# Later clip, roots and normalization in the third of four attention layers, and a new order of the visits between the scores

**Profiler page.** One profiled execution on the slowest core, in us unless ns is written; L12 is line 12 of the kernel. 1 busy time (PEld: TensorE's weight loads), 2 busy tenths in 40 slices (PEclk: granted clock), 3 DMA queues, 4 the chain that ended last, 5 costly groups with the idle time before them and its releaser, 6 DMA issues. The chain is left out here.

```text
span 4139.4 us, 57394 instructions
## 1 busy us (share of the span) xinstructions
PE 3822.6 (92%) x19776; PEld 2672.7 (65%) x19776; DVE 2255.0 (54%) x4755; ACT 1600.7 (39%) x2985; POOL 785.4 (19%) x439
## 2 busy tenths in 40 slices
PE   7999889999899998989999899998969999859996
PEld 2333378888788886878888788886833333246663
DVE  5777355555655555465555655556356666433331
ACT  2777633323332233133323332323216666624332
POOL 2121121111211112121111211103122333220000
PEclk8999899999999999999999999999979999979998
DMA  7776411011110101110110101101065565355663
GB/s 192 190 207 178 139 43 46 23 46 31 41 46 23 46 28 62 64 64 23 46 46 24 48 24 46 46 15 54 21 180 152 158 177 148 116 159 145 163 161 87
DMA packets 258444, 362.80 MB, mean 88 GB/s; under 512 B 28832, under 2 KB 138688, under 8 KB 257744
## 3 DMA queue, kind: packets, MB, share of 16 engines
q1 hardware_dynamic: 238704, 341.88, 29.7%
q10 hardware_dynamic: 19584, 18.88, 1.4%
HBM read 255.50 MB, written 105.17 MB: 87 GB/s over the span
## 5 line engine op out<-in xcount | busy, mean ns | idle before, releaser
L1395 DVE TENSOR_REDUCE l_nmax<-l_R 128x2 f32<-128x1024 f32 x512 | 608.8, 1220 | 279.6 <-PE l_R L1186 278.3
L2064 ACT ACTIVATE l_probs<-l_S,l_nmax 128x257 f32<-128x257 f32 x512 | 244.4, 477 | 1080.7 <-DVE l_nmax L2267 1078.4
L2159 POOL TENSOR_TENSOR l_w<-l_raw,l_w 128x1024 fp32r<-128x1024 f32 x128 | 306.3, 2395 | 1712.5 <-ACT l_w L2048 1712.5
L1305 ACT ACTIVATE l_pT<-l_R 128x1024 f32<-128x1024 f32 x512 | 509.6, 1025 | 180.5 <-PE l_R L1197 175.6
L2267 DVE TENSOR_REDUCE l_nmax<-l_S 128x1 f32<-128x257 f32 x512 | 214.4, 419 | 247.5 <-PE l_S L1897 244.4
L1897 PE MATMUL l_S<-l_k,l_q 128*128 128x257 f32 x1024 | 304.9, 379 | 2.6 <-DVE l_q L2249 2.6
L1508 PE MATMUL l_G<-l_w,l_ctx_hi 128*128 128x256 f32 x1024 | 306.2, 299 | 0.0
L1508 PE MATMUL l_G<-l_hid_hi,l_w 128*128 128x512 f32 x640 | 275.2, 430 | 23.0 <-DVE l_hid_lo L1716 23.0
L1510 PE MATMUL l_G<-l_w,l_ctx_lo 128*128 128x256 f32 x1024 | 289.0, 282 | 0.0
L1509 PE MATMUL l_G<-l_w,l_ctx_hi 128*128 128x256 f32 x1024 | 289.0, 282 | 0.0
L1186 PE MATMUL l_R<-l_ks,l_qs 48*128 48x512 f32 (+1 forms) x1024 | 234.2, 458 | 50.9 <-DMA l_ks<-l_parts 22.8
(11 more groups left out here) (223 smaller groups left out, 7816.5 us busy)
## 6 DMA issues: line engine op xcount, KB each, us to landing
l_parts<-l_hi SPq DMA_DIRECT2D x128, 256.0 KB, 4.1
l_qs<-l_parts SPq DMA_DIRECT2D x64, 384.0 KB
l_ks<-l_parts SPq DMA_DIRECT2D x64, 384.0 KB
l_parts<-l_lo SPq DMA_DIRECT2D x64, 256.0 KB, 5.6
l_o_rows<-l_oT SPq DMA_DIRECT2D x64, 256.0 KB, 7.8
l_raw<-in_L_xattn_wk_dram SPq DMA_DIRECT2D x32, 512.0 KB, 6.5
l_raw<-in_L_xattn_wv_dram SPq DMA_DIRECT2D x32, 512.0 KB
l_raw<-in_L_xattn_wq_dram SPq DMA_DIRECT2D x32, 512.0 KB, 5.6
```

Of the source, the lines that this page charges most:

```text
L1305: act.activation(pT[:, k % NP, :, :], ring[ring_at["E", n, u] % RING][:, :, :], ACT.Exp, scale=SCALE).then_inc(expd, 1)
L1395: dve.tensor_reduce(nmax[:, hp // 4, hp % 4, :, qt], ring[ring_at["S", n + 1, u] % RING][:, :, :], AX.X, ALU.max, negate=True)\
L2064: act.activation(probs[:, s % 4, :], S[s % 2][:, 0:KEYS], ACT.Exp, bias=nmax[:, s % 4:s % 4 + 1], accum_out=rsum[:, s % 4:s % 4 + 1]).then ...
L2159: pool.tensor_tensor(w[kind][1], r, w[kind][0].bitcast(F32), ALU.subtract).then_inc(w_lo[kind], 1)
```

**Old kernel.**

| what | value |
|---|---|
| time, median of 3 runs | 4135.31 us (4128.84 to 4138.53) |
| the profiled execution: its time, its span | 4141.21 us, 4139.4 us |
| mean granted TensorE clock of the span | 0.962 |
| busy over the span: TensorE, VectorE, ScalarE, GpSimd | 92%, 54%, 39%, 19% |
| a stretch inside the third layer, 3411 to 3476 us: TensorE, VectorE, ScalarE, GpSimd busy | 60.91, 42.79, 41.44, 19.63 of 65 us |
| the same stretch: granted TensorE clock, DMA share | 0.97, 0.59 |

**Reference program.**

```python
q = einsum('oc,bct->bot', Wq, x) + bq        # 16 heads of 16 channels, 512 positions
k = einsum('oc,bct->bot', Wk, kv) + bk
v = einsum('oc,bct->bot', Wv, kv) + bv
attn = softmax(where(kv_mask, einsum('bhqd,bhdk->bhqk', q * scale, k), -inf))
mean = einsum('bhqk,bhkd->bhqd', attn, v)
ex2  = einsum('bhqk,bhkd->bhqd', attn, v * v)
std  = sqrt(relu(ex2 - mean * mean))         # "clip" is the relu, one of the "roots" this sqrt
xn   = masked_instance_norm(x, mask)         # (x - mean_x) / sqrt(relu(var_x) + eps): the other root
out  = (xn * std + mean) * mask
```

**Modification.** Clip, roots and normalization move by three units each (six slots), and the visits between the scores of the third layer stand at other slots. The number of visits of each kind is the same; `k0` is no longer halved, `k1` and `v1` are. The orders of work on GpSimd and SyncE stay as they are.

```diff
     if l2:
-        VISITS = {1: "q0", 4: "O", 6: "m1 O", 9: "k0a", 10: "O O O O", 13: "O", 15: "O", 18: "O O", 21: "k0b O O", 24: "q1",
-                  26: "O", 29: "k1", 31: "O", 34: "O O", 37: "O", 39: "O", 42: "v0", 44: "O O", 47: "O O", 49: "m0 O O O O",
-                  52: "v1", 53: "O", 55: "O O", 58: "O", 60: "O", 62: "O"}
+        VISITS = {1: "O O", 4: "q0", 7: "O O", 10: "k0", 12: "O O m1", 14: "O", 16: "q1", 19: "O O O", 22: "O O O", 24: "k1a",
+                  26: "O", 29: "O", 31: "O", 34: "O O", 37: "O", 39: "O", 41: "k1b", 44: "O O", 47: "m0 O", 50: "O O O",
+                  53: "v0", 55: "O O O", 58: "v1a O", 59: "v1b", 61: "O", 62: "O"}
...
-                    if l2 and exists(n - 1) and u == 24:
+                    if l2 and exists(n - 1) and u == 27:
                         act.wait_ge(clipped, n)
                         act.activation(small[:, 7, :], small[:, 6, :], ACT.Sqrt, bias=eps[:, :]).then_inc(roots, 1)
                         act.activation(sq[:, :, :], sq[:, :, :], ACT.Sqrt).then_inc(roots, 1)
...
-                        if u == 21:
+                        if u == 24:
                             clip(n - 1)
-                        if u == 26:
+                        if u == 29:
                             normalize(n - 1)
```

**Effect.** Change in run time: +0.66%.

The changed kernel takes 4165.01 us (median of 4 runs, 4160.19 to 4167.23), the kernel before 4136.92 us beside it; the ratio is 1.0066, 95% interval 1.0049 to 1.0084. The profiled execution has a span of 4158.4 us, 19.0 us more than before. Busy times are nearly the same, as the page of the changed kernel shows; that does not speak against a loss, since the number of instructions is unchanged and the loss is in waits and in the speed of the products.

The account below looks back on a forecast made before the run. TensorE, working nearly all of a 69 us batch, was taken to bound the third layer. Clip and roots terms cancel; late maxima add 1 to 4 us in four batches, about 4 in each of the last two: 15 us slower, 4150 us (4122 to 4172).

Parts of the forecast that it names:

- The clip's wait: Third layer, TensorE behind the clip: k1's late split delays the variance, idle about 4.8 us a batch instead of 3.27.
- three weighings in slot 55: Third layer: should cover the roots on ScalarE, which cost TensorE 1.35 us; about 1.3 us saved a batch.
- The late store: SyncE's queue: store leaves about 6 us into the next batch, maxima land late; 1 to 4 us a batch in four batches.
- a fixed 28.8 us: SyncE's queue: stacking, sums and the second half's maxima behind the store went in 28.8 us after it.
- the last two batches: Third layer's end: late maxima have less work to cover them, about 4 us lost in each.
- The landing of the maxima: Second half's maxima land at 33 to 36 us of the batch; the turned scores want them at 32.4.
- The prediction's other side: SyncE's queue drains sooner, maxima land in time, clip and roots cease to stall: 35 us less, 4100 us; faster 0.2.
- half-speed products behind the clip: TensorE, third layer: some half-speed products follow the wait at the clip; no size given.

**Why the change made the kernel slower, and where the prediction was right and wrong.**

**The main cause.** The clip was moved later, but two pieces of work on which it and the next batch depend were moved later still. GpSimd splits the keys' second half, k1, before it joins the moments and forms the variance for the clip; with the last part of k1 in slot 41 instead of 29 the clip waits for GpSimd again. And the normalization, now behind the last half of v1 in slot 59, lets the output's store go out only in the next batch; SyncE's list holds the sums and the second half's maxima behind that store. Each was undone alone. With the end of k1 back in slot 31 and nothing else changed, the kernel took 4136.44 us, 0.9984 of the kernel before, where the change had 1.0066: some 34 us. With the normalization one unit earlier it took 4144.67 us, 1.0005 of the kernel before: some 25 us. With both undone it took 4110.6 us, 0.9925 of the kernel before: the two account for the whole loss, and they hid a gain of 0.75% in the rest of the new order.

**The clip's wait: right.** The prediction held that the late split of k1 delays the join and the variance, and put the idle time of TensorE behind the clip at about 4.8 us a batch instead of 3.27. The trace after shows 4.73 to 4.76 us in the four middle batches; before, the wait varied from 1.93 to 3.92 us there. It also held that three weighings in slot 55 would cover the roots: that wait fell from 9.4 to 0.6 us in all. In the four middle stretches the waits behind the clip rose from 11.7 to 19.0 us and the waits for the roots fell from 5.4 us to nothing, so the two nearly cancelled in idle time, as forecast, with 1.9 us left over. Small waits for a maximum elsewhere, 3.2 us in all, came on top and were not forecast.

**The late store: right in the middle batches, but sized too low.** The prediction held that the store slips into the next batch and that the maxima follow it after a fixed 28.8 us. In the four middle batches 28.2 to 29.6 us passed before and 26.9 to 29.0 after. The turned scores then waited 2.08, 2.87, 4.04 and 1.70 us for the maxima, 10.7 us together, where 1 to 4 us each was forecast and about 7 us went into the sum (15 us less the 8 us of the last two batches). The landing of the maxima, put at 33 to 36 us of the batch, does not follow from the prediction's own figures: a store at 6 us and 28.8 us behind it give 34.8 us for the issue, and from the issue to the turned scores that stood waiting for it another 2.3 to 2.5 us passed. The prediction's other side, that the list would drain sooner because the sums are ready earlier, came to 0.9 us on average and did not bring the maxima in time; with the normalization, and so the store, one unit earlier, the wait fell from 11.3 to 2.4 us over the layer.

**TensorE's clock: the term that was left out.** The prediction named half-speed products behind the clip but gave them no price, and it gave the new wait for the maxima only its idle time. In the four middle stretches, 277.0 us before and 300.6 after, 14.2 us of the 23.6 are idle time and 9.4 us are the same products running longer: TensorE was busy 267.6 instead of 258.2 us, at a granted clock of 0.92 to 0.95 instead of 0.95 to 0.98. After the 4.04 us wait eight weighing products took 3.63 us instead of 1.91. The value projections took 16.0 us before and 23.9 after for the same 64 products, since their first half, v0, now stands right behind the clip's wait; the weighings, which stood there before, went from 131.6 to 129.2 us. With both waits taken away the granted clock was 1.00 in all four stretches. The Trainium skill names two states of the clock in "TensorE: Matmul & The Clock Gate", Part 1, 1.2 and 2.4 GHz; the trace agrees, as 3.63 to 1.91 us is a factor of 1.9. The Trainium skill also warns in "Trainium Kernel Development and Optimization", Performance Expectations, that matmul busy time is a bad metric for how close a kernel is to roofline. No run here measures that distance; what the trace shows is that TensorE was busier in the slower kernel, with about 290 products in each stretch before and after.

**The last two batches: wrong path.** The prediction gave them about 4 us each, for late maxima with less work left to cover them. The turned scores waited 0.59 us for the maxima in the first of them and not at all in the second. The step that failed is the fixed time from store to maxima: 24.7 and 17.0 us passed there, not 28.8, and 25.2 and 19.1 us in the kernel before, whose trace could have told it. The late store did cost some 4 us in the second batch, but by another path. The load of the mask (`l_keep`) stands behind the store in SyncE's list, VectorE masks `x` only when it has landed, ScalarE stood 2.70 us for that ahead of its squares (L1318), and TensorE's weighing stood 3.97 us for ScalarE's copy behind them; before, no wait for that copy was over 1.4 us. With the normalization one unit earlier this wait was 1.15 us, with only k1 moved back 4.47 us. Whether it hid a wait for the maxima no run separates. That the figure for this batch came out at 4 us was luck. Rows of the changed kernel:

```profile
3596.98 0.41 SPq L1070 DMA_DIRECT2D x<-l_y  x1
...
3597.93 0.76 SPq L1077 DMA_DIRECT2D l_keep<-l_mask_by_batch  x1
...
3614.00 0.54 SPq L1007 DMA_DIRECT2D l_qs<-l_maxima  x2
```
```profile
3603.41 0.69 DVE L1349 CUSTOM_DVE_ANT_0 l_x_res<-l_x_res,l_keep 128x512 f32<-128x512 f32 x1 [11.54 <-DMA l_keep<-l_mask_by_batch]
```
```profile
3604.76 0.63 ACT L1318 ACTIVATE l_sq<-l_x_res 128x512 f32<-128x512 f32 x1 [2.70 <-DVE l_small L1349]
```
```profile
3560.14 0.50 PE L1197 MATMUL l_R<-l_qs,l_ks 51*128 51x512 f32 x2 [0.59 <-DMA l_qs<-l_maxima]
...
3608.55 4.33 PE L1228 MATMUL l_O<-l_pT,l_vb 128*33 128x512 f32 x12 [3.97 <-ACT l_oT L1285]
```

No keys are left to split in these batches, so the join is not held up: TensorE's wait behind the clip, 2.79 us before, fell to 0.55 us in the first of the two.

**The size.** Forecast were 15 us, from terms that add up to 12 to 24; measured are 28 us between the medians (20 to 35 by the interval of the ratio) and 24.3 us in the third layer of the two profiled executions. In the four middle stretches about 7 us were forecast and 23.6 measured: 9.4 us are the products that ran longer, 3.7 the larger waits for the maxima, and the rest lies in the waits behind the clip and smaller ones. A smaller error of the other sign stands against that: of the 8 us for the last two batches the waits show 4.6, most of it on a path that the prediction did not have.

**What to carry to other kernels.**

When a step is moved later to give its inputs time, look on every engine at what stands ahead of those inputs in the order of issue, and do not move that further than the step itself: here one half piece in slot 41 and one unit of the normalization turned a gain of 0.75% into a loss of 0.66%. An engine that is 19% busy can still set the pace, if its one order puts a late piece ahead of an early need. A wait of TensorE is worth more than its idle time, since the products behind it may run at half speed; take that from rows of the same trace, such as 3.63 us beside 1.91 for the same eight products. And a time read in the middle of a loop need not hold in its last turns: from store to maxima it was 28.2 to 29.6 us in the middle batches of the kernel before, and 25.2 and 19.1 us in the last two batches.

**What was not expected of the hardware.**

The length of an idle time did not alone tell how the clock went on. After 1.35 us of idle time the next products of the kernel before ran at full speed (0.50 us for a pair), after 1.93 us in another batch a pair took 0.80 us at once, and after 3.18 us in a third a pair took 0.49 us and the slowing set in behind it, with eight weighing products in 3.59 us. After 2.08 us in a batch of the changed kernel (last fence) eight weighing products ran at full speed:

```profile
3210.31 0.80 PE L1197 MATMUL l_R<-l_qs,l_ks 51*128 51x512 f32 x2 [1.93 <-DVE l_nmax L1395]
```
```profile
3349.72 0.49 PE L1197 MATMUL l_R<-l_qs,l_ks 51*128 51x512 f32 x2 [3.18 <-DVE l_nmax L1395]
3350.14 3.59 PE L1228 MATMUL l_O<-l_pT,l_vb 128*33 128x512 f32 x8
```
```profile
3261.83 0.50 PE L1197 MATMUL l_R<-l_qs,l_ks 51*128 51x512 f32 x2 [2.08 <-DMA l_qs<-l_maxima]
...
3262.49 1.91 PE L1228 MATMUL l_O<-l_pT,l_vb 128*33 128x512 f32 x8
```

And the two waits were nearly independent in their price, within some 0.2% of uncertainty: taking away one or the other gained 0.82% and 0.61%, taking away both 1.41%.
